# Attention scores computed as two 64-row groups, each with the keys of its own four heads

### What does this kernel compute?

```python
q = (x @ Wq + bq).reshape(B, N, NUM_HEADS, HEAD_DIM)      # N = 512 rows, 16 heads of 16
k = (y @ Wk + bk).reshape(B, M, NUM_HEADS, HEAD_DIM)      # M = 64 keys
scores = jnp.einsum('bnhd,bmhd->bhnm', q, k) * scale
attn = jax.nn.softmax(scores, axis=-1)
out = jnp.einsum('bhnm,bmhd->bnhd', attn, v).reshape(B, N, IMAGE_DIM)
```

### What does the change do?

Each 128-row product with 512 columns is replaced by two products with 64 rows and 256 columns: rows 0 to 63 of a chunk hold the first four heads and rows 64 to 127 the other four, and each group has only its own four heads' keys. `k_bd` shrinks to half its columns, with a `group_mask` that is 1 for a row's head within its group. The first group of both chunks writes to the first bank, the second group of both chunks to the second bank. VectorE's maxima and subtractions go over one bank at a time as before, and put the heads back in their order by strided patterns.

```diff
--- before.py
+++ after.py
@@ -21,6 +21,9 @@
 NT = B * TB
 DK = D // P
 HC = P // HD
+G = 2
+GP = P // G
+GH = HC // G
 PAIRS = H // 2
 F1 = 2 * D
 FK = F1 // P
@@ -120,7 +123,8 @@
         rw = sb("rw", [P, DK, E])
         rb = sb("rb", [P, E])
         k_t = sb("k_t", [P, DK, B * M])
-        k_bd = sb("k_bd", [P, DK, B, HC * M])
+        k_bd = sb("k_bd", [P, DK, B, GH * M])
+        group_mask = sb("group_mask", [P, GH])
         v_blk = [sb(f"v_blk{l}", [P, B, PAIRS, 2 * HD]) for l in range(2)]
 
         q_t = sb("q_t", [P, DK, N])
@@ -410,6 +414,8 @@
             nc.gpsimd.affine_select(out=head_mask[:], in_=head_mask[:], compare_op=ALU.is_ge, fill=0.0, base=HD - 1,
                                     pattern=[[HD, HC]], channel_multiplier=-1).then_inc(p_const, 1)
             pool.wait_ge(p_const, 20)
+            nc.gpsimd.tensor_tensor(group_mask[:], head_mask[:, 0:GH], head_mask[:, GH:HC], ALU.add).then_inc(p_const, 1)
+            pool.wait_ge(p_const, 21)
             layer_norm_rstd(pool, ln["l0"], 1)
 
             def spread_keys(l):
@@ -417,9 +423,9 @@
                 for b in range(B):
                     for m in range(DK):
                         nc.gpsimd.tensor_tensor(
-                            k_bd[:, m, b, :].rearrange("p (h s) -> p h s", h=HC),
-                            k_t[:, m, b * M:b * M + M].unsqueeze(1).to_broadcast([P, HC, M]),
-                            head_mask[:].unsqueeze(2).to_broadcast([P, HC, M]), ALU.mult).then_inc(p_kbd, 1)
+                            k_bd[:, m, b, :].rearrange("p (h s) -> p h s", h=GH),
+                            k_t[:, m, b * M:b * M + M].unsqueeze(1).to_broadcast([P, GH, M]),
+                            group_mask[:].unsqueeze(2).to_broadcast([P, GH, M]), ALU.mult).then_inc(p_kbd, 1)
 
             spread_keys(0)
 
@@ -664,8 +670,11 @@
                 if i >= 2 and 0 in chunks:
                     pe.wait_ge(s["v_sub"], TB * n + i - 1)
                 for m in chunks:
-                    last = nc.tensor.matmul(s_bank[i % 2][m][:], q_t[:, m, P * i:P * i + P],
-                                            flat(k_bd[:, m, bass.ds(n, 1), :]), start=True, stop=True)
+                    for g in range(G):
+                        rows = slice(GP * g, GP * g + GP)
+                        last = nc.tensor.matmul(s_bank[i % 2][g][:, GH * M * m:GH * M * m + GH * M],
+                                                q_t[rows, m, P * i:P * i + P], flat(k_bd[rows, m, bass.ds(n, 1), :]),
+                                                start=True, stop=True)
                 if DK - 1 in chunks:
                     last.then_inc(s["t_s"], 1)
 
@@ -1342,23 +1351,27 @@
                             :, :, half * HD:half * HD + HD].unsqueeze(1).to_broadcast([M, 2, PAIRS, HD]),
                         ALU.add).then_inc(v_vbd, 1)
 
+            def group_heads(per_head, r):
+
+                return per_head.rearrange("p (m g h) -> p g m h", m=DK, g=G)[:, r]
+
             def scores(l, n, i):
                 s = att[l]
                 g = TB * n + i
                 dve.wait_ge(s["t_s"], g + 1)
-                for m in range(DK):
-                    last = nc.vector.tensor_reduce(s_max[:, i, HC * m:HC * m + HC],
-                                                   s_bank[i % 2][m][:].rearrange("p (h s) -> p h s", h=HC),
+                for r in range(G):
+                    last = nc.vector.tensor_reduce(group_heads(s_max[:, i, :], r),
+                                                   s_bank[i % 2][r][:].rearrange("p (m h s) -> p m h s", m=DK, h=GH),
                                                    AX, ALU.max)
                 last.then_inc(s["v_max"], 1)
                 dve.wait_ge(s["v_max"], g + 1)
                 if i >= 2:
                     dve.wait_ge(s["t_pt"], 2 * g - 2)
-                for m in range(DK):
+                for r in range(G):
                     last = nc.vector.tensor_tensor(
-                        probs[:, i % 2, 512 * m:512 * m + 512].rearrange("p (h s) -> p h s", h=HC),
-                        s_bank[i % 2][m][:].rearrange("p (h s) -> p h s", h=HC),
-                        s_max[:, i, HC * m:HC * m + HC].unsqueeze(2).to_broadcast([P, HC, M]), ALU.subtract)
+                        probs[:, i % 2, :].rearrange("p (m g h s) -> p g m h s", m=DK, g=G, h=GH)[:, r],
+                        s_bank[i % 2][r][:].rearrange("p (m h s) -> p m h s", m=DK, h=GH),
+                        group_heads(s_max[:, i, :], r).unsqueeze(3).to_broadcast([P, DK, GH, M]), ALU.subtract)
                 last.then_inc(s["v_sub"], 1)
 
             def sums(l, n, i):
```

### What does the profiler show before the change?

How to read it: one execution, slowest core, us unless ns; L and a number is a source line. 1 busy time by engine, 2 the same in 40 slices (tenths; PEclk the granted TensorE clock), 3 DMA queues, 4 the chain that set the end, 5 groups by cost and what they waited for, 6 DMA issues and landing times.

```text
span 626.6 us, 10395 instructions
## 1 busy us (share of the span) xinstructions
PE 520.7 (83%) x3422; PEld 390.8 (62%) x3430; DVE 383.9 (61%) x782; ACT 258.9 (41%) x441; POOL 260.4 (42%) x321
## 2 busy tenths in 40 slices
PE   5966989899694489999999999939588898567994
PEld 2433755658484289999999999934244454334653
DVE  4278888788824754343334422215788998858993
ACT  1133746354470053343334432311344444435984
POOL 3553435253410282211111111038245867737996
PEclk9976999989896579999999999985799999787999
DMA  6930010000146225751564201013000000000101
GB/s 207 292 118 1 1 34 2 33 2 1 35 157 214 71 64 187 248 207 45 206 234 156 95 17 33 14 45 97 4 1 0 2 0 1 1 1 0 35 33 67
DMA packets 28631, 46.36 MB, mean 74 GB/s; under 512 B 2381, under 2 KB 24921, under 8 KB 26553
## 3 DMA queue, kind: packets, MB, share of 16 engines
q1 hardware_dynamic: 24328, 39.02, 18.5%
q0 software_dynamic: 1680, 4.59, 2.5%
q10 hardware_dynamic: 2592, 2.36, 1.1%
HBM read 38.36 MB, written 7.60 MB: 73 GB/s over the span
## 4 chain that ended last, share of the span: by engine, by line
PE 47%; DVE 31%; issue 7%; POOL 6%; ACT 4%; DMA 3%; DVEq 0%; SPq 0%; ACTq 0%; POOLq 0%
PE bank L908 18%; PE bank L920 7%; DVE s_max L1350 5%; DVE probs L1358 4%; DVE p_sum L1368 4%; PE bank L656 4%; PE bank L769 3%; PE bank L986 2%; DVE ew L1309 2%; PE bank L667 2%; DVE stats L1287 2%; ACT probs L1053 2%; DVE xn L1309 2%; DVE x_res L1497 1%; DMA ew<-in_L_ffn_w 1%
## 5 line engine op out<-in xcount | busy, mean ns | idle before, releaser
L908 PE MATMUL bank<-q_t,ew 128*128 128x128 f32 x1152 | 137.5, 278 | 1.1 <-DVE probs_t L1626 0.5
L908 PEld LDWEIGHTS bank<-q_t,ew 128*128 128x128 f32 x1152 | 133.6, 194 | 2.7 <-DVE probs_t L1626 1.7
L464 POOL TENSOR_TENSOR probs<-probs,p_rcp 128x1024 f32<-128x1024 f32 x32 | 60.9, 1906 | 115.0 <-DVE p_rcp L1371 115.0
L1626 DVE TENSOR_TENSOR probs_t<-bank,probs 128x512 f32<-128x512 f32 x36 | 24.8, 690 | 75.5 <-ACT probs L1175 75.5
L667 PE MATMUL bank<-k_bd,q_t 128*128 128x512 f32 x128 | 65.2, 628 | 3.5 <-ACT q_t L1048 3.5
L523 POOL TENSOR_TENSOR token_now<-token_of,carried 128x1 uint32<-128x1 uint32 x17 | 8.4, 491 | 124.3 <-PE bank L894 124.3
L681 PE MATMUL bank<-ident,probs 128*128 128x128 f32 x256 | 38.4, 299 | 23.7 <-POOL probs L464 22.7
L681 PEld LDWEIGHTS bank<-ident,probs 128*128 128x128 f32 x256 | 31.8, 153 | 41.6 <-POOL probs L464 30.7
L1053 ACT ACTIVATE probs<-probs 128x1024 f32<-128x1024 f32 x32 | 33.9, 1058 | 57.5 <-DVE probs L1358 57.5
L1083 ACT COPY probs_t<-bank 128x512 f32<-128x512 f32 x64 | 34.7, 589 | 47.1 <-PE bank L681 47.0
L1350 DVE TENSOR_REDUCE s_max<-bank 128x8 f32<-128x512 f32 x64 | 40.3, 671 | 21.4 <-PE bank L667 21.3
(11 more groups left out here) (206 smaller groups left out, 1098.7 us busy)
## 6 DMA issues: line engine op xcount, KB each, us to landing
ew<-in_L_ffn_w SPq DMA_DIRECT2D x8, 2048.0 KB
ew<-in_L_ffn_w SPq DMA_DIRECT2D x8, 1024.0 KB, 5.8
slots_y<-xn ACTq DMA_DIRECT2D x18, 128.0 KB, 1.9
x_res<-in_x SPq DMA_DIRECT2D x4, 512.0 KB, 6.9
token_rows<-ew SPq DMA_DIRECT2D x4, 512.0 KB, 3.2
out_rows<-x_res SPq DMA_DIRECT2D x3, 512.0 KB, 2.9
w<-in_L_xattn_W SPq DMA_DIRECT2D x2, 512.0 KB, 8.7
ew<-in_L_ffn_w_gate SPq DMA_DIRECT2D x1, 1024.0 KB, 8.7
```

Of the source, the lines that this page charges most:

```text
L464: nc.gpsimd.tensor_tensor(p, p, p_rcp[:, i, :].unsqueeze(2).to_broadcast([P, H, M]), ALU.mult).then_inc(s["p_norm"], 1)
L908: last = nc.tensor.matmul(o[:, P * j:P * j + P], ew1[:, s, k, c0:c0 + P], xs_t[:, par, k, :], start=(k == 0), stop=(k == DK - 1))
```

### How long did it take before?

| | us |
|---|---|
| median of 3 runs | 629.05 |
| lowest and highest run | 628.01 and 654.66 |
| the profiled execution's own time | 628.45 |
| its span | 626.6 |
| TensorE matmul busy | 520.7 (83%) |
| VectorE busy | 383.9 (61%) |
| ScalarE busy | 258.9 (41%) |
| GpSimd busy | 260.4 (42%) |

### Faster or slower?

Run time went down by 0.82%.

The kernel after took 622.02 us, the median of 15 runs (619.77 to 627.76), against 628.01 us for the kernel before. The ratio is 0.9918, with a 95% interval of 0.9892 to 0.9944. Run again beside other kernels, on another occasion, it took 625.37 us (619.52 to 630.20) against 626.98, a ratio of 0.995 (0.9917 to 0.9984). The kernel before against itself gave 1.001 (0.9995 to 1.0025). The ratios leave out executions more than 1.5% above the fastest of their kernel, of which there was one of the kernel before (654.66 us) and one of the kernel after (630.20). So the change brings some 3 to 5 us by the ratios; the intervals of the two occasions overlap.

A forecast was written before the change was run, and what follows sets the result against it. No single engine was taken as the limit: the chain passes between TensorE and VectorE. Half of the scores' 13.2 us on it, 6.5 us, less about 1 us, gives 629 - 5.5 = 623.5 us, range 616 to 631.

The forecast's parts named there:

- the row groups run side by side, at about 1.0 us a tile instead of 1.9: Attention score products: two 64-row groups in different banks overlap, so a tile's scores take about 1.0 us for 1.9.
- the value product's four column groups: Basis for the expected overlap: 128 value products in four column groups took 0.17 us each, 32 full-width ones 0.52 us.
- The busy time was foretold to fall to 35 us: TensorE's busy time for the score products' line was to fall from 65 us to some 35.
- half of the chain's 13.2 us would be saved, less 1 us: Score products hold 13.2 us of the chain of waits; half is 6.5 us, less about 1 us, leaving 5.5 us saved.
- the 1 us taken off: Deduction from the saving, about 1 us, for mode changes, doubled number of weight loads and waits that move to VectorE.
- The milder failure: Score products' row groups don't overlap; only the extra weight loads cost, ending near 632 us; no separate chance given.
- nobody waits for long for GpSimd's key spreading: GpSimd's spreading of keys is halved, but nobody waits for it long; no saving was counted for it.
- the clock is the strongest way to the other side, to 642 us: Sparser matmuls lower the clock in inner attention stretches, ending near 642 us; chance of slower by over 2%: 0.04.

### Why was the prediction right in its time and wrong in its parts?

The prediction was 623.5 us with a range of 616 to 631, and the kernel took 622.02 us. The size came out, but the sum that led to it had two errors that cancel, so that it came so close is luck.

*The main cause of the measured outcome.* Two products of 64 rows into different banks overlap: a tile's scores take 1.13 us instead of 1.98, and with full-width products of the same number and size in their place they took 1.91 again. This pays where nothing else holds the batch: about 1.4 us at the start (the first two tiles' scores take 2.00 us instead of 3.67, and the way from the first score product to the first batch's last MLP products 45.2 us instead of 46.6) and about 1.4 us between the last expert tile and the first output product of the second attention (62.2 to 62.7 us in four traces with row groups, 63.4 to 64.2 in five without). The third part comes from GpSimd: with its key operations covering 256 columns, VectorE's first lowering of expert weights takes 2.7 to 3.3 us instead of 6.7, and the expert stage is on average 2.7 us shorter (187.0 to 184.3; 2.3 without a gap of 1.8 us that TensorE has in one trace alone). Together that is 5.1 to 5.5 us, against 5.1 by the timed ratio of 0.9918 and 3.1 by that of a second occasion, 0.995. Both parts are needed: with full-width products over the packed keys the kernel took 628.15 us (1.0004 of the kernel before, 0.9991 to 1.0017), and with the row groups but the keys spread over 512 columns 626.25 (0.9982, 0.996 to 1.0004). So what each part brings by itself is less than its share in this sum, which is read from single traces.

*That the row groups run side by side, at about 1.0 us a tile instead of 1.9.* Right in kind, and a little too good in size. The prediction took this from the value product's four column groups. The Trainium skill, "TensorEngine Tiling (Array Packing)", section "Theoretical Speedup", gives up to 2 times for contractions of at most 64 rows; the trace has 1.98 / 1.13 = 1.75. The busy time was foretold to fall to 35 us and fell to 41.6: a tile takes 1.13 us, one whose two chunks are issued apart 0.70 us for each, and those in a stretch at half clock 2.08.

*That half of the chain's 13.2 us would be saved, less 1 us.* This step failed for the inner batches of the first attention, with three places and 5.7 of the 13.2 us. Two of them lie in periods that were 36.72 and 36.83 us before and 36.80 and 36.91 after; the third lies in the stretch from the start, which gained 1.4 us behind the first score product where the first two tiles' scores alone gave 1.67. VectorE got the scores 0.82 us earlier, and its row normalisation then stood still for GpSimd's bias addition, 2.88 us for 2.05. With the addition moved away the normalisation took 1.38 us in both kernels, yet the batches of the two still differed by only 0.1 to 0.2 us, because TensorE's turn of the fourth tile waits for GpSimd's normalisation, which the scores don't reach. So the chain named the score products, but two other paths were less than 1 us shorter.

Of the 1 us taken off, the doubled weight loads cost nothing that can be seen: full-width products of the doubled number kept TensorE busy for 65.9 us, against 65.2. No run shows a cost of changing modes by itself. The milder failure, row groups that don't overlap, was put near 632 us; with the overlap taken away and the packed keys kept it was 628.15.

*That nobody waits for long for GpSimd's key spreading.* This step failed too, and hid 2 to 3 us of gain in the expert stage. The prediction looked for an instruction that waits for the keys. What mattered was who stands still while they are being written, and that shows as a duration, 6.71 us for an operation whose like takes 2.29, and not as a wait. With 256 key columns it took 2.7 to 3.3 us, with row groups or without.

*That the clock is the strongest way to the other side, to 642 us.* Not realised at that size, but real. The gap ahead of the router's turns went from 1.26 to 2.43 us. In one trace of the kernel after the clock stayed at its upper level through the gap and the router products behind it; in another it fell to half, and two batches took 37.97 and 38.69 us instead of 36.8 and 36.9. Of 27 executions of the kernel after, the eleven at a mean clock of 0.902 or more took 619.5 to 621.2 us, the three at 0.898 622.3 to 623.7, and the thirteen at 0.895 or less 622.0 to 630.2. The kernel before ran at 0.906 to 0.915 in all of 52 executions measured beside other kernels. The lower clocks go with the row groups: in every kernel that has them the mean clock was 0.880 to 0.908, in every one that has not 0.904 to 0.920. On the first occasion seven of 15 executions were at 0.902 or more, on the second four of 12, which goes with the ratios of 0.9918 and 0.995. The Trainium skill, "TensorE: Matmul & The Clock Gate", section "HAM oscillation — how this bites in real kernels", warns of idle gaps that bring the lower clock back in every round of a loop; the trace with the slower batches agrees, in both of them, while the other trace, with gaps of 2.43 and 2.45 us and batches of 36.8 and 36.9 us, does not.

What stays open: the shorter key spreading alone, in the kernel before, shortened the expert stage by 2.7 us in its trace, but the timed ratio was 0.9991 (0.9971 to 1.0011). Its trace, like the one with full-width products over packed keys, has a slower last batch of the first attention (38.3 and 38.4 us for 36.6), with part of it at half clock, before the second layer's keys are touched; the kernel before with the bias addition moved has 37.5. The four traces with row groups have 36.5 to 36.6 there. Two traces of the unchanged kernel before have 36.6 too, so whether the row groups save time in that batch, or it is chance where the clock falls, isn't shown. How much of the stage's gain reaches the end when it comes alone isn't settled.

### What carries over to other kernels?

A piece on the chain of waits is worth at most the distance to the next path. Before pricing it, look at what starts earlier because of it, and what that will run beside: here a VectorE normalisation ran into a GpSimd addition and gave the saving of the inner batches back. Read durations as well as waits: an operation that took three times as long as its like was standing still for another engine, and the cause was work whose result nobody read yet. Time saved on TensorE ahead of a wait became idle time here (2.43 us for 1.26), and in some executions was paid back in clock.

### What did the runs show of the hardware?

- Two 64-row products into different PSUM banks overlap to 1.75 times the speed of full-width ones; the same four products at full width took as long as two twice as wide (65.9 and 65.2 us), so the doubled weight loads cost nothing visible.
- VectorE stood still for GpSimd in two kinds of operation: a `tensor_scalar` of 0.40 us took up to 1.91 us beside an addition, and a `tensor_tensor` with both inputs in SBUF took 6.7 us for 2.3 beside eight key operations of 1.0 us. Beside key operations of 0.6 us it got in between two of them in four traces, at 2.7 to 2.8 us, and in a fifth stood still until all were through, at 3.3 us; why it gets in or doesn't wasn't tested.
- Ahead of a fall of the clock from 2.4 to 1.2 GHz, TensorE had idled 2.4 us at a stretch; in another execution, after a gap of 2.45 us, it stayed at 2.4 GHz for the rest of the batch. The mean granted clock of the kernel ranged from 0.882 to 0.908 after and from 0.906 to 0.915 before.
